# Block offsets read into registers four groups at a time in a graph network kernel

**Trace summary.** One profiled execution on the slowest core, in us unless ns is written; L12 is line 12 of the kernel. 1 busy time (PEld: TensorE's weight loads), 2 busy tenths in 40 slices (PEclk: granted clock), 3 DMA queues, 4 the chain that ended last, 5 costly groups with the idle time before them and its releaser, 6 DMA issues. The chain is left out here.

```text
span 2656.4 us, 78792 instructions
## 1 busy us (share of the span) xinstructions
PE 2112.2 (80%) x20612; PEld 1817.1 (68%) x20613; DVE 1889.9 (71%) x8077; ACT 1390.7 (52%) x4080; POOL 1714.7 (65%) x1841
## 2 busy tenths in 40 slices
PE   7699867664988888788888787777777777778777
PEld 6688766664777777656666567666767767767777
DVE  8799868553888888677778865655656666666666
ACT  1377556543777777656666574333433333344335
POOL 7377777777777777705411116777777777777765
PEclk8799989776999999989999899999999999999998
DMA  9355453113555555478878612222222222222211
GB/s 255 83 122 125 119 122 89 55 47 79 147 142 140 140 143 142 132 185 211 211 193 197 148 43 61 53 52 52 53 53 52 52 52 52 53 53 53 52 43 49
DMA packets 428329, 272.67 MB, mean 103 GB/s; under 512 B 351840, under 2 KB 395946, under 8 KB 427962
## 3 DMA queue, kind: packets, MB, share of 16 engines
q1 hardware_dynamic: 198904, 108.04, 16.5%
q0 software_dynamic: 54176, 96.13, 13.7%
q10 hardware_dynamic: 175010, 65.62, 9.9%
HBM read 148.45 MB, written 127.59 MB: 104 GB/s over the span
## 5 line engine op out<-in xcount | busy, mean ns | idle before, releaser
L1359 POOL DMA_INDIRECT edge_in_src_order<-ring_u,ring_p x784 | 771.6, 984 | 251.7 <-issue 209.5
L2027 POOL DMA_INDIRECT a_rows<-src_table,src_c x782 | 738.7, 945 | 257.8 <-issue 238.0
L2150 ACT ACTIVATE h<-ps_h 128x512 f32<-128x512 f32 x208 | 124.2, 597 | 581.1 <-PE ps_h L2109 541.7
L2104 PE MATMUL ps_h<-a_rows,ident 128*128 x1664 | 236.2, 285 | 209.3 <-SPq L2038 208.4
L2104 PEld LDWEIGHTS ps_h<-a_rows,ident 128*128 128x128 f32 x1664 | 201.6, 191 | 240.7 <-issue 240.6
L1604 PEld LDWEIGHTS bank<-m,dstT 128*128 128x128 f32 x1568 | 204.5, 203 | 216.8 <-issue 215.6
L2062 DVE TENSOR_TENSOR hsumT<-hsumT,ps_s 128x128 f32 x832 | 239.2, 288 | 158.7 <-issue 69.4
L1604 PE MATMUL bank<-m,dstT 128*128 x1568 | 235.3, 296 | 132.3 <-ACT bank L1735 117.8
L2071 DVE TENSOR_SCALAR ohd_f<-niota,dloc_c 128x128 f32<-128x128 bf16 x832 | 186.4, 313 | 200.1 <-PE ps_s L2118 171.4
L1452 DVE TENSOR_TENSOR_SCAN top<-same,top,bank 96x512 f32<-96x512 bf16 x221 | 280.7, 1270 | 67.5 <-PE bank L1640 63.0
L1632 PE MATMUL bank<-msg,wnet_s 97*96 97x512 f32 x444 | 240.0, 622 | 54.8 <-DVE top L1452 53.5
(11 more groups left out here) (352 smaller groups left out, 4784.1 us busy)
## 6 DMA issues: line engine op xcount, KB each, us to landing
u_in<-edge_in_src_order SPq DMA_DIRECT2D x222, 192.0 KB
running_max<-row ACTq DMA_DIRECT2D x222, 192.0 KB
rowt<-src_row SPq DMA_DIRECT2D x222, 130.0 KB
running_max<-zero_rows ACTq DMA_DIRECT2D x37, 576.0 KB
edge_in_src_order<-ring_u,ring_p POOLq DMA_INDIRECT x784
a_rows<-src_table,src_c POOLq DMA_INDIRECT x782
dge_attributes_by_column<-in_edge_attrT SPq DMA_DIRECT2D x8, 784.0 KB, 11.1
dstT<-dge_attributes_by_column SPq DMA_DIRECT2D x196, 32.0 KB
```

Source lines behind the costliest of these rows:

```text
L1359: pool.indirect_dma_start(u_d, bass.IndirectOffsetOnAxis(ring_p[:, j:j + 1], 0), ring_u[:, j, :], None).then_inc(sent[i % 4], 16)
L2027: pool.indirect_dma_start(a_rows[:, c % (4 * RING), :], None, a_d, bass.IndirectOffsetOnAxis(src_c[:, c:c + 1], 0)).then_inc(got[g % RING] ...
L2104: m.matmul(ps_h[k][:, j, :], ident[:], a_rows[:].rearrange("p c d -> p (c d)")[:, bass.ds(slot[j], D)], start=(j == 0), stop=False, skip_g ...
```

**Starting point.**

| | before |
|---|---|
| time, median of 3 | 2663.01 us (2660.39 to 2665.74) |
| profiled execution | 2658.01 us, span 2656.4 us |
| TensorE (PE) busy | 2112.2 us (80%) |
| VectorE (DVE) busy | 1889.9 us (71%) |
| ScalarE (ACT) busy | 1390.7 us (52%) |
| GpSimd (POOL) busy | 1714.7 us (65%) |
| mean granted TensorE clock | 0.948 of full speed |

**Task.**

```python
edge_index = jnp.stack([src, dst])          # dst is sorted, src is random

# layer 0, row = src, col = dst
msg_1 = x @ W_m1.T + b_m1
msg_2 = x @ W_m2.T + b_m2
msg_e = edge_attr @ W_me.T + b_me
msg = relu(msg_1[row] + msg_2[col] + msg_e)
msg = relu(msg @ W_net.T + b_net)
agg = segment_max(msg, row, num_segments=N_NODES)
out = x @ W_o1.T + b_o1 + (agg @ W_o2.T + b_o2)
x = layernorm(x + out)

# layer 1
message = mlp2(concatenate((x[src], x[dst])))
aggregated = segment_sum(message, dst, num_segments=N_NODES)
x = layernorm(x + x + mlp2(concatenate((x, aggregated))))
```

**Modification.** A helper `offsets_of` loads the offsets of four groups when the group's number modulo four is 0 and keeps the registers in a list; the next three groups take theirs from the list. It is used in both `stage` functions (VectorE and ScalarE, two values a group each, eight in one load), in `product` (TensorE, four a group, sixteen in one load) and in `seed` (ScalarE, the same). The load now stands in front of the waits on semaphores in `stage` and `product`, and behind the first of three in `seed`.

```diff
+                def offsets_of(engine, row, i, u, kept, last, width, lo=0, count=GB):
+
+                    if u == 0:
+                        m = min(4, count - i) if isinstance(i, int) else 4
+                        rows = row[:, 4 * i:4 * i + 4 * m] if isinstance(i, int) else row[:, bass.ds(4 * i, 16)]
+                        part = rows.rearrange("p (g f) -> p g f", f=4)[:, :, lo:lo + width]
+                        kept[:] = offsets(nc, engine, part, last)
+                    return kept[width * u:width * u + width]
...
+                        kept_m = []
+
                         def stage(i, u, n):
+                            at = offsets_of(mybir.EngineType.DVE, sf_row, i, u, kept_m, (NB - 1) * 3 * F, 2)
                             wait(dve, pre_ready, i - 1)
-                            at = offsets(nc, mybir.EngineType.DVE, sf_row[0:1, bass.ds(4 * i, 2)], (NB - 1) * 3 * F)
                             for j in range(2):
                                 last = v.tensor_copy(m1_s[:, u % 2, j, :], m1[:, bass.ds(at[j], 3 * F)])
...
+                        kept_f = []
+
                         def product(i, u, n):
+                            at = offsets_of(mybir.EngineType.PE, pf_row, i, u, kept_f, ND * F - F, 4, count=CG)
                             pe.wait_ge(rec_in[u], 16 * (n + 1))
                             pe.wait_ge(seeded, i + 2)
-                            at = offsets(nc, mybir.EngineType.PE, pf_row[:, 4 * i:4 * i + 4], ND * F - F)
...
+                        kept_x = []
+
                         def seed(i, u, n):
 
                             act.wait_ge(x_chain, ND)
+                            at = offsets_of(mybir.EngineType.Activation, xs_row, i, u, kept_x, ND * F - F, 4, count=CG)
                             act.wait_ge(seeded, i + 1)
                             wait(act, u_ready, i)
-                            at = offsets(nc, mybir.EngineType.Activation, xs_row[:, 4 * i:4 * i + 4], ND * F - F)
...
+                        kept_m = []
+
                         def stage(i, u, n):
+                            at = offsets_of(mybir.EngineType.Activation, sf_row, i, u, kept_m, (NB - 1) * 3 * F, 2, lo=2)
                             wait(act, pre_ready, i - 1)
-                            at = offsets(nc, mybir.EngineType.Activation, sf_row[0:1, bass.ds(4 * i + 2, 2)], (NB - 1) * 3 * F)
```

**Forecast.** GpSimd's scatters bind up to 1133 us, so savings there are worth nothing; then VectorE binds 132 src-ordered groups. Saving about 0.2 us a group gives 26 us: 2637 us forecast, range 2622 to 2653.

**Outcome.** The edit hardly moved the run time (-0.18%).

| | before | changed |
|---|---|---|
| time, median of 20 runs | 2664.53 us (2660.09 to 2671.1) | 2659.11 us (2655.56 to 2663.72) |
| ratio, 95% interval | | 0.9982 (0.9976 to 0.9989) |
| span of the profiled execution | 2656.4 us | 2656.2 us |
| instructions in the profile | 78792 | 78045 |

The kernel is faster by 5.4 us, 0.18%, where 26 us were forecast; the time lies above the range. The profiled execution of the kernel before (2658.01 us) was 6.5 us quicker than the median of its runs, so the two spans are not compared; the stages are.

What follows compares the result with a forecast made beforehand.

Steps and rivals of the forecast that it cites:

- within 0.2%: Whole kernel: the forecast outcome that its time stays within 0.2% of the kernel before; chance 0.08, against faster 0.86.
- The mechanism: In 132 src-ordered groups running alone, VectorE is the tighter engine; fewer offset loads save about 0.2 us a group, 26 us.
- this term of the sum: VectorE's load of eight values in the src-ordered loop: about 1.1 us, paid back from 1.84 us saved per four groups.
- TensorE's bound: Src-ordered loop: TensorE's round without waits takes 2.53 us a group, just below the 2.6 us forecast for VectorE.
- the 35 us that it gave for a cheap load: Src-ordered loop: if eight values cost hardly more than two, TensorE's 2.53 us becomes the bound and 35 us go.
- off the path: Src-ordered loop: ScalarE's load stands in front of a wait, so it was claimed not to hold the loop; no size given.
- The scatter stage: Up to 1133 us GpSimd's indirect DMAs, one every 1.26 us, bind; savings there end in VectorE's 20.13 us wait, worth nothing.
- The rival: Src-ordered loop: eight separate reads, 0.5 us or more each, hold every fourth group over 4 us; 20 to 70 us slower; 0.06.

**Why the prediction missed.**

**The direction was right, the size was not.** Faster by 26 us was forecast, to 2637 us; 5.4 us were measured, 2659.11 us, a ratio of 0.9982; that lies in "within 0.2%", to which the forecast gave 0.08. The mechanism was taken to be: loads of offsets hold VectorE in the 132 src-ordered groups that run alone; one load in place of four frees it. VectorE was not freed, so the direction came right for another reason than the one forecast.

**The main cause: a load of eight values with gaps between them holds its engine about as long as four loads of two adjacent ones did.** The forecast had put the load of eight at 1.1 us, worked out from loads of two and four values, all adjacent. In the table of offsets each group has four values, VectorE's pair and then ScalarE's, so the eight values of one engine are four pairs with gaps. In the changed kernel VectorE idled 1.80 us per four groups in front of its copies, and 1.85 us with four loads in the kernel before: it saved nothing. With eight adjacent values in place of the four pairs, and the number of loads, values and registers the same (wrong table blocks, so the result is not the reference's), it idled 0.44 us and the kernel took 2606.18 us. That is 54 us less than the 2660.48 us of the changed kernel with one more register operation ahead of some waits elsewhere, which all these variants have. Sixteen adjacent values, of which each engine uses its eight, cost 0.92 us; that kernel computes the reference and took 2633.17 us. The step that failed is this term of the sum, 1.1 us where 1.80 us were measured.

The trace's own records of the loads say the same, 1180 to 1440 us, VectorE, on average: 0.73 us for two adjacent values, 0.74 for eight, 1.24 for sixteen, 2.12 for eight as four pairs with gaps. Some 0.3 us of each load run behind the compare ahead of it. Four loads of 0.73 us had that hidden four times, one of 2.12 us only once, and so 2.9 us of loads and 2.1 us of load left nearly the same idle time.

**TensorE's bound was mis-sized too.** Its round without waits was read as 2.53 us, from the start of the matmul of the second linear layer (`net`) to the end of the last one-hot matmul of the group. The changed kernel shows 2.33 us from `net` to `net` when nothing is waited for; with eight adjacent values the whole loop ran at 2.32 us a group. The trace of the kernel before had such rounds too, just behind the start of the loop:

```profile
1152.15 1.05 PE L1632 MATMUL bank<-msg,wnet_s 97*96 97x512 f32 x2
...
1154.48 1.05 PE L1632 MATMUL bank<-msg,wnet_s 97*96 97x512 f32 x2
```

The next `net` starts 0.16 us before the last one-hot matmul has ended, so start to end counts some 0.2 us too much. This did not make the miss, since the forecast's 26 us did not rest on that bound; but the 35 us that it gave for a cheap load were too few, and with eight adjacent values 58 us went against the kernel before.

**ScalarE was not off the path.** The forecast took its load as hidden, since it stood in front of a wait. One load of eight with gaps left ScalarE idle for 2.71 us in the timeline, longer than TensorE's round of 2.33 us (the load itself took 2.25 of them), and 36.1 of the 40.4 us that TensorE waited for table blocks in 300 us were for ScalarE's copies. With sixteen adjacent values on ScalarE alone the kernel took 2645.36 us, on both engines 2633.17 us: against 2660.48 us, ScalarE's load gave 15 us, and VectorE's 12 more on top of that. By this, ScalarE's load would have stood in the way even with VectorE's at the forecast's price; how the kernel does with VectorE's load alone made cheaper was not run.

**Where the 5.4 us came from.** VectorE's idle time is about the same, but bunched. Before, the groups were held one by one and TensorE's round was 2.8 us on average. Now three rounds of 2.33 us and one of 3.95 us make 10.94 us, 2.74 us a group. Over a hundred groups in the middle of the loop (from its 21st scan on) the two traces have 282.1 and 274.5 us, 7.6 us less; in the twenty groups before them the changed kernel is 2.3 us behind, for a reason that stays open. From the first scan of the groups that run alone to the last but one it is 370.7 us (1138.60 to 1509.32) and 365.8 us (1142.67 to 1508.51), 4.9 us less. The runs place it there too, if weakly: with the old loads put back on both copying engines the kernel was 1.4 us below the kernel before measured beside it (0.9995, 0.9986 to 1.0004), with the new ones 4.3 us (0.9983, 0.9974 to 0.9992), and the two intervals overlap.

**The scatter stage was read rightly.** The forecast said that what the new loads save in that stage (in `seed` and `product`) is worth nothing, as GpSimd's scatters set the end of the stage. With the new loads in those two alone the ratio was 0.9995 (0.9986 to 1.0004), while VectorE's wait for the last scatter grew from 20.13 to 79.84 us. In the traces the last scatter was issued at 1132.09 us before, 1135.62 in the changed kernel and 1136.80 with these two alone. That is not shown to be a cost of the change: the profiled execution of the kernel before was itself 6.5 us quicker than its median, and by the medians these two alone cost nothing.

**The rival said separate reads at 0.5 us a value, over 4 us in all, and a slower kernel.** It saw that eight values might not come as one. The price was 1.8 us of idle time for a load of 2.1 us, about the idle time that the four old loads had cost, so the change broke even on VectorE and did not turn slower. Nor was it a price for each value: eight adjacent ones took 0.74 us.

What stays open: by what rule gaps are priced. Four pairs and eight single values, both within sixteen places, cost nearly the same (1.80 and 1.92 us), eight adjacent ones 0.44 us and sixteen 0.92 us; neither a price for each value nor one for each run fits all four. That the loads now stand in front of the waits was not tried by itself, and a table in which each engine's eight values lie next to each other, with the right blocks, was not built.

**What to carry to other kernels.**

When several register loads are folded into one, put the values that one engine needs next to each other in the table first: a load of eight values cost 1.80 us of idle time with gaps and 0.44 us without, and the kernel's gain went from 0.2% to 2.2% (with the wrong blocks copied, the work being the same; the correct kernel that loads all sixteen gained 1.2%). Look for the records of the loads themselves in the trace, as idle time leaves out what is hidden behind other work. Price a new form of an instruction from rows of the same form; a row of two or four adjacent values said nothing of eight with gaps. Take an engine's round from start to start in a stretch where it does not wait, and ask of every engine that feeds it whether its one long gap still fits into that round.

**What the runs showed of the hardware.**

- A register load from SBUF showed as idle time of VectorE of 0.46 us for two adjacent values, 0.44 us for eight, 0.92 us for sixteen, and 1.80 us for eight as four pairs with gaps. Its own record is longer, by the part that runs behind other work: 0.73, 0.74, 1.24 and 2.12 us on average, and 2.26 us for every second of sixteen. The Trainium skill, "DMA: Bandwidth & Descriptors", section "Latency and other measured facts", names a floor of about 600 ns for a `tensor_load`, and says that the compiler unrolls four times by default to spread it out. The averages for adjacent values lie above that floor, but the shortest load of two was recorded at 0.52 us, a little below it.
- ScalarE's load is no dearer of itself: 0.69 us for two adjacent values, 0.66 for eight, 1.53 for sixteen, 2.29 for four pairs with gaps. Its idle time per four groups was longer than VectorE's all the same, 74.5 / 109 x 4 = 2.73 us with four pairs and 57.7 / 118 x 4 = 1.96 us with sixteen adjacent values. In the timeline of the changed kernel its load started at 1304.67, when its copy of 1303.91 had ended and a DMA had been issued, so nothing hid it; VectorE's started at 1302.93, while a compare ran.
- TensorE's granted clock was down to 0.50 (1.2 GHz) after the wait ahead of the loop and came back to 1.00 (2.4 GHz) once TensorE had worked for some us; a longer wait did not make it come back later. Below are stretches of 2 us, each beginning 4 us after the loop's first `net`: the kernel before (TensorE idle 20 us ahead of it), the changed one (60 us), the changed one with the register operation elsewhere (59 us), and the new loads in `product` and `seed` alone (80 us). Behind the length of the stretch come busy times and counts of PE, PEld, DVE, ACT and POOL, then the granted clock, DMA share and GB/s:

```profile
1143.93:1145.93 2.00, 2.00 (x16) 1.36 (x15) 1.56 (x5) 1.18 (x3) 0.00 (x0) 0.93 0.71 186
...
1148.00:1150.00 2.00, 2.00 (x10) 1.15 (x9) 0.82 (x3) 0.69 (x1) 0.00 (x0) 0.50 0.75 186
...
1147.68:1149.68 2.00, 2.00 (x19) 1.45 (x18) 0.83 (x3) 0.96 (x2) 0.00 (x0) 1.00 0.78 187
...
1148.64:1150.64 2.00, 2.00 (x16) 1.45 (x15) 1.57 (x5) 1.18 (x3) 0.00 (x0) 0.86 0.74 183
```

With the same wait of 60 us the clock was back in one trace and not in the other, and with 80 us it came back about as with 20. The second `net` of the loop took 1.10, 1.97, 1.05 and 1.07 us in the same order. Why the two traces with 60 us differ stays open.

- A lower mean clock is no sign of a slower kernel here: from 1100 to 1160 us it was 0.83 before and 0.58 in the changed kernel, as TensorE had less left to do there (busy for 37.2 and for 15.4 of the 60 us).
